# Ids of one-hot features spread by TensorE instead of by broadcast DMA, and one feature alone with four pairs

## The diff under test

The ids of all nine one-hot features are loaded once, 9 x 512, and converted to 16-bit floating point. For features 0 to 4 TensorE multiplies them with a selector (`pick`), which writes the ids of one feature to all partitions in PSUM, and ScalarE copies them to `ids_sb`. The ids of features 5 to 8 still come by one broadcast DMA, issued behind table 4. One feature is worked alone instead of three, and four pairs instead of three follow; tables 1 and 2 are now loaded whole. The load of the dense features is issued behind table 3 instead of table 5. The order of the first items of TensorE follows the new units. The diff:

```diff
--- before.py
+++ after.py
@@ -23,7 +23,7 @@
 
 
 
-N_ALONE = 3
+N_ALONE = 1
 UNITS = [[n] for n in range(N_ALONE)] + [[n, n + 1] for n in range(N_ALONE, N_ONEHOT, 2)]
 LAST_UNIT = len(UNITS) - 1
 
@@ -54,11 +54,16 @@
 Q_PER_GROUP = Q // GROUPS_PER_TILE
 
 
-IDS_PIECES = [(0, 1), (1, N_ALONE), (N_ALONE, N_ONEHOT)]
-
-
-FIRST_ITEMS = [("unit", 0), ("unit", 1), ("unit", 2), ("single",), ("unit", 3), ("group", 0, 1), ("dense",), ("unit", 4),
-               ("group", 1, 1), ("group", 2, 1), ("unit", 5)]
+IDS_PIECES = [(0, 1), (1, 3), (3, 5)]
+IDS_BY_DMA = (5, 9)
+
+
+FIRST_ITEMS = [("unit", 0), ("unit", 1), ("single",), ("unit", 2), ("group", 0, 1), ("dense",), ("unit", 3),
+               ("group", 1, 1), ("group", 2, 1), ("unit", 4)]
+
+SPREADS_BEHIND = {("unit", 0): (2,)}
+IDS_COPIES = {0: (2,)}
+DENSE_BEHIND, IDS_BEHIND = 3, 4
 UNITS_ITEM = {u: FIRST_ITEMS.index(("unit", u)) for u in range(len(UNITS))}
 
 
@@ -138,6 +143,9 @@
         single_rows = sb("single_rows", [P, TILES, DIM])
         rows = sb("rows", [P, ROWS_RING, DIM])
         dense_sb = sb("dense_sb", [P, TILES, DIM])
+        oh_ids_i = sb("oh_ids_i", [N_ONEHOT, BATCH], mybir.dt.int16)
+        oh_ids = sb("oh_ids", [N_ONEHOT, BATCH], f16)
+        pick = sb("pick", [N_ONEHOT, N_ONEHOT, P], f16)
         ids_sb = sb("ids_sb", [P, N_ONEHOT, BATCH], mybir.dt.int16)
         table = sb("table", [ROW_PARTS, TABLE_RING, ROWS_PER_PART, DIM])
         table_hi = sb("table_hi", [ROW_PARTS, SPLIT_RING, ROWS_PER_PART, DIM], f32r)
@@ -174,10 +182,16 @@
             return ids_sb[0:ROW_PARTS, UNITS[u][0]:UNITS[u][-1] + 1, :].rearrange("p f b -> p (f b)")
 
 
+        def ids_out(piece):
+            first, end = IDS_PIECES[piece]
+            return xps[:, 2:2 + end - first] if piece % 2 else gps[:, 0:end - first]
+
+
         high = mps[0:ROW_PARTS].rearrange("p h c -> p (h c)")
 
         gidx_loaded, dense_loaded = sem("gidx_loaded"), sem("dense_loaded")
-        ids_loaded = [sem(f"ids_loaded{i}") for i in range(len(IDS_PIECES))]
+        oh_ids_loaded, oh_ids_ready, pick_ready = sem("oh_ids_loaded"), sem("oh_ids_ready"), sem("pick_ready")
+        ids_spread, ids_ready, ids_loaded = sem("ids_spread"), sem("ids_ready"), sem("ids_loaded")
         table_loaded = [sem(f"table_loaded{i}") for i in range(TABLE_RING)]
         half_loaded = [sem(f"half_loaded{n}") for n in range(N_ALONE)]
         half_hi, half_lo = sem("half_hi"), sem("half_lo")
@@ -281,12 +295,6 @@
         def _(sp):
             sp.dma_start(gidx[:], gather_ids).then_inc(gidx_loaded, 16)
             sp.wait_ge(gidx_loaded, 16)
-            def load_ids(piece):
-                first, end = IDS_PIECES[piece]
-                sp.dma_start(ids_sb[:, first:end, :], onehot_ids[first:end].rearrange("f b -> (f b)").unsqueeze(0).to_broadcast(
-                    [P, (end - first) * BATCH])).then_inc(ids_loaded[piece], 16)
-
-            load_ids(0)
             for n in range(N_ONEHOT):
                 r = n % TABLE_RING
                 if n >= TABLE_RING:
@@ -299,11 +307,11 @@
                 else:
                     sp.dma_start(table[0:ROW_PARTS_MAIN, r], rows_of[0:ROW_PARTS_MAIN]).then_inc(table_loaded[r], 16)
                     sp.dma_start(table[ROW_PARTS_MAIN:, r], rows_of[ROW_PARTS_MAIN:]).then_inc(table_loaded[r], 16)
-                if n == 1:
-                    load_ids(1)
-                elif n == N_ALONE:
-                    load_ids(2)
-                elif n == N_ALONE + 2:
+                if n == IDS_BEHIND:
+                    first, end = IDS_BY_DMA
+                    sp.dma_start(ids_sb[:, first:end, :], onehot_ids[first:end].rearrange("f b -> (f b)").unsqueeze(0).to_broadcast(
+                        [P, (end - first) * BATCH])).then_inc(ids_loaded, 16)
+                if n == DENSE_BEHIND:
                     sp.dma_start(dense_sb[:], dense).then_inc(dense_loaded, 16)
             sp.dma_start(wd[:], w_dense).then_inc(wd_loaded, 16)
             sp.dma_start(wp[:], w_pairs).then_inc(weights_loaded, 16)
@@ -345,6 +353,14 @@
 
         @block.scalar
         def _(act):
+            act.dma_start(oh_ids_i[:], onehot_ids).then_inc(oh_ids_loaded, 16)
+
+            def copy_ids(piece):
+                first, end = IDS_PIECES[piece]
+                act.wait_ge(ids_spread, piece + 1)
+                nc.scalar.copy(ids_sb[0:ROW_PARTS, first:end, :].rearrange("p f b -> p (f b)"),
+                               ids_out(piece)[0:ROW_PARTS].rearrange("p f b -> p (f b)")).then_inc(ids_ready, 1)
+
 
             def split_high(n):
 
@@ -386,6 +402,8 @@
 
             act.wait_ge(ones_ready, 1)
             nc.scalar.copy(warm[:], ones[:])
+            copy_ids(0)
+            copy_ids(1)
             split_high(0)
 
             before = 0
@@ -396,6 +414,8 @@
                 before = UNITS_ITEM[u]
                 for n in following:
                     split_high(n)
+                for piece in IDS_COPIES.get(u, ()):
+                    copy_ids(piece)
             copy_xps(before)
             before += 1
 
@@ -486,9 +506,14 @@
 
             dve.wait_ge(iota_made, 2)
             nc.vector.tensor_copy(row_id[:], row_id_i[:]).then_inc(row_id_ready, 1)
+            dve.wait_ge(masks_made, 1)
+            nc.vector.tensor_copy(pick[:], ident[0:N_ONEHOT, 0:N_ONEHOT].unsqueeze(2).to_broadcast(
+                [N_ONEHOT, N_ONEHOT, P])).then_inc(pick_ready, 1)
             dve.wait_ge(base_step, 5)
             dve.wait_ge(gidx_loaded, 16)
             nc.vector.tensor_scalar(row_of[:], gidx[:, TILES:], part_base[:, 0:1], None, ALU.add).then_inc(row_of_ready, 1)
+            dve.wait_ge(oh_ids_loaded, 16)
+            nc.vector.tensor_copy(oh_ids[:], oh_ids_i[:]).then_inc(oh_ids_ready, 1)
             dve.wait_ge(row_id_ready, 1)
 
             def split_low(n):
@@ -505,9 +530,10 @@
                                         ALU.subtract).then_inc(lo_ready, 1)
 
             for u, unit in enumerate(UNITS):
-                for piece, (first, _) in enumerate(IDS_PIECES):
-                    if first == unit[0]:
-                        dve.wait_ge(ids_loaded[piece], 16)
+                if unit[0] < IDS_BY_DMA[0]:
+                    dve.wait_ge(ids_ready, 1 + next(i for i, (_, end) in enumerate(IDS_PIECES) if unit[-1] < end))
+                elif unit[0] == IDS_BY_DMA[0]:
+                    dve.wait_ge(ids_loaded, 16)
                 if 0 < u < N_ALONE:
                     split_low(u)
                 width = len(unit) * BATCH
@@ -661,9 +687,24 @@
                         last = nc.tensor.transpose(home[:, 0, x * P:(x + 1) * P], rows[:, (item[1] + x) % ROWS_RING, :], ident[:])
                     last.then_inc(xps_filled, 1)
 
+            def spread_ids(piece):
+                first, end = IDS_PIECES[piece]
+                if piece >= 2:
+                    pe.wait_ge(ids_ready, piece - 1)
+                for n in range(first, end):
+                    last = nc.tensor.matmul(ids_out(piece)[:, n - first, :], pick[:, n, :], oh_ids[:], start=True, stop=True)
+                last.then_inc(ids_spread, 1)
+
+            pe.wait_ge(pick_ready, 1)
+            pe.wait_ge(oh_ids_ready, 1)
+            spread_ids(0)
+            spread_ids(1)
             pe.wait_ge(masks_made, 2)
-            for i in range(len(FIRST_ITEMS)):
+            for i, item in enumerate(FIRST_ITEMS):
                 fill_xps(i)
+                if item in SPREADS_BEHIND:
+                    for piece in SPREADS_BEHIND[item]:
+                        spread_ids(piece)
             next_item = [len(FIRST_ITEMS)]
 
             def groups(n):
```

## The program it belongs to

```python
e = jnp.stack([tbl_0[ids[:, 0]], ..., tbl_25[ids[:, 25]]], axis=1)
combined = jnp.concatenate([dense[:, None, :], e], axis=1)        # 512 x 27 x 128
inter = jnp.einsum('bfd,bgd->bfg', combined, combined)
z = jnp.concatenate([dense, inter[:, iu, ju]], axis=1)            # the 351 pairs above the diagonal
h = jnp.concatenate([z, dense], axis=1)                           # 512 x 607
h = jnp.maximum(h @ W_top1 + b_top1, 0.0)                         # 607 x 512
h = jnp.maximum(h @ W_top2 + b_top2, 0.0)                         # 512 x 256
y = h @ W_top3
```

## The kernel as it stood

| what | value |
|---|---|
| median of 3 runs (lowest to highest) | 114.67 us (113.43 to 116.74) |
| profiled execution: its time | 113.32 us |
| profiled execution: span of the core | 111.6 us |
| TensorE matmul (PE) busy | 90.2 us, 81% of the span |
| ScalarE (ACT) / VectorE (DVE) / GpSimd (POOL) busy | 44.9 / 52.7 / 69.2 us |
| moved by DMA | 12.54 MB, mean 112 GB/s |

### Its profile

How to read it: one execution, slowest core, us unless ns; L and a number is a source line. 1 busy time by engine, 2 the same in 40 slices (tenths; PEclk the granted TensorE clock), 3 DMA queues, 4 the chain that set the end, 5 groups by cost and what they waited for, 6 DMA issues and landing times.

```text
span 111.6 us, 3385 instructions
## 1 busy us (share of the span) xinstructions
PE 90.2 (81%) x1492; PEld 75.7 (68%) x1492; DVE 52.7 (47%) x106; ACT 44.9 (40%) x78; POOL 69.2 (62%) x78
## 2 busy tenths in 40 slices
PE   0019999940899999999999669999979799983992
PEld 0017766720678888898988459979968599772980
DVE  4068899872998964894004211720116311106221
ACT  5039285709943298644014401441322313322030
POOL 5777777877777776777776777677777750000000
PEclk9999999997559999999999999999999999999999
DMA  0399999999999997212222222212221120000000
GB/s 13 88 295 243 272 216 306 213 218 242 233 226 242 274 214 213 75 47 47 76 56 47 53 68 56 53 47 66 57 53 47 47 73 3 6 6 0 0 6 1
DMA packets 5503, 12.54 MB, mean 112 GB/s; under 512 B 2014, under 2 KB 2142, under 8 KB 5488
## 3 DMA queue, kind: packets, MB, share of 16 engines
q1 hardware_dynamic: 3312, 7.86, 28.2%
q0 software_dynamic: 2176, 4.46, 16.5%
HBM read 12.31 MB, written 0.00 MB: 110 GB/s over the span
## 4 chain that ended last, share of the span: by engine, by line
PE 62%; DMA 18%; DVE 7%; ACT 5%; issue 4%; SPq 2%; DVEq 0%
DMA table<-tbl 17%; PE xps L631 9%; PE mps L726 8%; PE xps L632 7%; PE xps L661 6%; PE gps L684 6%; PE xps L684 6%; PE mps L748 5%; PE gps L632 3%; PE gps L631 3%; PE mps L722 3%; PE gps L738 2%; DVE z L536 2%; ACT xt L374 2%; DVE table_lo L503 2%
## 5 line engine op out<-in xcount | busy, mean ns | idle before, releaser
L342 POOL DMA_INDIRECT rows<-sixteen_tables,row_of x64 | 63.5, 992 | 19.5 <-issue 18.6
L520 DVE TENSOR_SCALAR onehot<-ids_sb,row_id 125x512 fp32r<-125x512 int16 (+1 forms) x48 | 27.0, 625 | 3.6 <-DMA ids_sb<-onehot_ids 3.6
L631 PE MATMUL xps<-onehot,table_hi 125*128 125x256 f32 (+1 forms) x48 | 16.9, 372 | 4.9 <-DVE table_lo L503 4.9
L374 ACT COPY xt<-xps 128x512 f32<-128x512 f32 (+2 forms) x17 | 9.2, 562 | 16.9 <-PE xps L661 16.9
L632 PE MATMUL xps<-onehot,table_lo 125*128 125x256 f32 (+1 forms) x48 | 15.7, 347 | 0.0
L607 PE MATMUL xps<-onehot,table_hi 125*128 125x512 f32 x24 | 9.2, 504 | 8.0 <-DVE onehot L520 8.0
L631 PEld LDWEIGHTS xps<-onehot,table_hi 125*128 125x128 f32 x48 | 10.0, 209 | 6.5 <-DVE table_lo L503 5.1
L565 DVE TENSOR_SCALAR h<-mps,b_sb 128x128 f32<-128x128 f32 x10 | 3.5, 348 | 20.4 <-PE mps L726 13.8
L607 PEld LDWEIGHTS xps<-onehot,table_hi 125*128 125x128 f32 x24 | 5.5, 233 | 10.8 <-issue 8.8
L503 DVE TENSOR_TENSOR table_lo<-table,mps 125x1024 fp32r<-125x1024 f32 (+1 forms) x9 | 9.3, 1038 | 6.2 <-ACT mps L365 6.2
L726 PE MATMUL mps<-pairs_t,wp 117*128 117x128 f32 x72 | 10.2, 278 | 0.9 <-DVE pairs_t L551 0.9
(11 more groups left out here) (68 smaller groups left out, 110.7 us busy)
## 6 DMA issues: line engine op xcount, KB each, us to landing
table<-tbl SPq DMA_DIRECT2D x6, 480.0 KB
table<-tbl SPq DMA_DIRECT2D x6, 240.0 KB
rows<-sixteen_tables,row_of POOLq DMA_INDIRECT x64, 7.1
ids_sb<-onehot_ids SPq DMA_DIRECT2D x1, 768.0 KB, 12.3
wp<-w_pairs SPq DMA_DIRECT2D x1, 702.0 KB
wd<-w_dense SPq DMA_DIRECT2D x1, 512.0 KB, 12.9
w_sb<-w SPq DMA_DIRECT2D x1, 512.0 KB
ids_sb<-onehot_ids SPq DMA_DIRECT2D x1, 256.0 KB, 6.4
```

Source lines behind the costliest of these rows:

```text
L342: nc.gpsimd.indirect_dma_start(rows[:, c % ROWS_RING, :], None, sixteen_tables, bass.IndirectOffsetOnAxis(ap=row_of[:, c:c + 1], axis=0),) ...
L374: nc.scalar.copy(xt[:, t].rearrange("d (s q) m -> d q s m", q=Q)[:, q:q + nq, :, SIXTEEN_SLOT:SIXTEEN_SLOT + 16], home[:, 0, 0:item[2] * P ...
L520: nc.vector.tensor_scalar(onehot[:, step % ONEHOT_RING, 0:width], ids_of(u), row_id[:, k:k + 1], None, ALU.is_equal).then_inc(onehot_dve, 1)
L631: nc.tensor.matmul(o, table_hi[:, r, k, :], ids, start=(k == 0 and (x == 0 or u < LAST_UNIT)), stop=False)
```

## A guess before measuring

TensorE was taken to bound the kernel from 28.3 us on, late tables the stretch before. Earlier start 4.8 plus half pace 2.4 minus new gap 1.2 gives 6 us off 114.7: 108.7 us, range 105.5 to 112.5.

## Timing with the edit

The kernel now needs 3.8% less time.

The changed kernel took 109.8 us median of 4 runs (109.07 to 112.56), the kernel before 114.05 us on the same chip (4 runs, 113.43 to 116.74): ratio 0.9623, 95% interval 0.9509 to 0.9738. The profiled execution took 109.88 us, its span 108.1 us.

The account below looks back on a forecast made before the run.

Parts of the forecast that it names:

- TensorE is the bound from 28.3 us on: Most of the kernel: TensorE busy nearly without a break from 28.3 us to the end; only the stretch before can move.
- Table 4 lands 5 us sooner, near 20 us: Load queue in the head: 896 KB less at 163 KB per us lands table 4 about 5 us sooner than 25.05.
- Features 3 and 4 start near 23.5 us, 4.8 us sooner, and no longer at half pace, another 2.4 us: TensorE at features 3 and 4: start near 23.5 instead of 28.34 us; about 12 matmuls leave half pace, 2.4 us.
- The new gap costs 1.2 us: TensorE behind feature 0: features 1 and 2 wait until near 16 us, a gap of 2 to 3 us, charged 1.2.
- The conversions and copies end near 6 us and cost nothing: Start of the kernel: small conversions, three spreading matmuls, two ScalarE copies end before the first half table lands; no cost.
- The stages behind the last pair stay as they are: End of the kernel: the stages behind the last pair are unchanged, about 65 us of TensorE.
- The strongest rival, half pace in front of each pair, 115.5 us: New gaps before each pair bring half pace three times, 2.4 us each: about 115.5 us; chances 0.11 within 2%, 0.05 slower.

## Afterwards

### Why the prediction was right, and where its terms were off

The forecast was 108.7 us (105.5 to 112.5), faster. The change took 109.8 us against 114.05 us: direction and mechanism held, the sizes of four terms did not, all on the side of a smaller gain: 4.2 us instead of 6. (Table n is that of one-hot feature n, 0 to 8; a gap is idle time of TensorE; half pace is matmuls of 512 columns 0.43 us apart instead of 0.23.)

**The main cause.** The kernel is faster because 896 KB fewer bytes stand in the queue ahead of table 4 and 384 KB fewer ahead of table 2, so that TensorE goes through the one-hot features sooner: it starts the eight transposes in front of the last pair at 41.95 us instead of 46.31. With everything of the change kept and the old bytes put back in the queue, table 4 landed 3.2 us later than without them on that chip, the transposes started at 44.19 us, and the kernel took 112.8 us, no better than the kernel before there (112.4); with the new grouping alone and the old ids it was 44.17 us and 112.7. So neither the new source of the ids nor the grouping shows a gain by itself. The change itself was not run on that chip; its gain was 4.2 us on the first and 1.6 us on a third.

**The bytes alone are not all of the gain.** With the spread ids and the old grouping the medians were 111.0 against 112.4 us and, on the third chip, 110.0 against 111.9. But at a like mean granted clock this kernel took as long as the kernel before (109.73 to 110.76 against 109.93 to 110.94 us at 0.984), and the change did not (109.66 to 110.69 against 111.29 to 114.88 us at 0.968 to 0.970). With the old grouping features 3 and 4 wait for VectorE once the tables come sooner (its split of table 4 runs from 24.42 us, they start at 25.69); with the new one TensorE is busy with features 1 and 2 from 17.1 us on. That both parts are needed at a like clock is read from few runs, and why is argued, not shown.

**TensorE is the bound from 28.3 us on.** Right for most of it. In the changed kernel it is busy for 21.40 of 21.40 us between 20.6 and 42.0 us and for 14.00 of 14.00 up to 56 us, then for over 90% up to 95 us, and for 1.48 of the 3.80 us behind that, where it waits for ScalarE and VectorE.

**Table 4 lands 5 us sooner, near 20 us.** Too much: 21.77 us instead of 25.07 in the first traces, 3.3 us; 20.88 instead of 22.94 on another chip. Restoring the 896 KB moved the landing by 3.2 us, 280 KB per us, against the 163 that the forecast took as a mean over a stretch that had the start of the queue (a DMA share of about 0.1 up to 4 us) and the gathers in it.

**Features 3 and 4 start near 23.5 us, 4.8 us sooner, and no longer at half pace, another 2.4 us.** The half pace term came out to a tenth: up to the transposes behind it their pair took 9.81 us before (28.34 to 38.15) and 7.38 us after (26.40 to 33.78), 2.43 us less. The start did not: 26.40 us, 1.94 us sooner. By the later landing alone it would have been about 25 us (an estimate: 21.77 and the 3.25 us that the split took before; VectorE ended it at 25.1); the rest is that TensorE was still busy with features 1 and 2.

**The new gap costs 1.2 us.** This term was mis-sized as well. The forecast saw the gap (2 to 3 us; measured 3.18) and said that the clock may fall there. It fell to 0.53 of full speed from 17.1 to 20.6 us, the lower of its two levels, 1.2 GHz, for most of that window, after TensorE had stood idle. Measured at the transposes in front of the last pair, 46.31 us before and 41.95 after, the gain was 4.36 us; with the other terms as forecast, 4.8 + 2.4, the charge comes to 2.8 us. Two things made TensorE late there: 1.7 us of half pace, shown by the run in which the gap was filled with added matmuls whose result is not used (the pair took 7.26 instead of 8.96 us), and about 1 us that the pair started at 17.08 us and not near 16. The late table 4 would have cost about 1.5 of the 2.8 us even without them, so the charge for the gap and the error of the landing are not to be added. The Trainium skill, "TensorE: Matmul & The Clock Gate", section "What's actually happening", says that TensorE's clock stands at a throttled level by default and that activity releases it. This case's trace agrees: the two matmuls that spread the ids of features 1 and 2, among TensorE's first, take 1.05 us, two like them at 13.30 us take 0.60 us, and behind the gap the pair's matmuls went from half to full pace at 20.5 us, with TensorE busy since 17.08. The clock rows do not show the first of these: they stand at 1.00 there.

**The conversions and copies end near 6 us and cost nothing.** Nearly: the second copy ended at 6.49 us, the split of the first half table began at 6.39, and the first feature's matmuls started at 7.11 us, against 7.96 before.

**The stages behind the last pair stay as they are.** By the time from the eight transposes to the end, off by 0.85 us in the profiled execution (65.3 us before, 66.15 after): the clock fell again, behind the short waits for the last pairs, and 24 matmuls took 4.31 instead of 2.68 us. The forecast had no term for that.

**The strongest rival, half pace in front of each pair, 115.5 us.** It did not come: half pace came with one pair only. TensorE had no gap in front of the others. Its sum is a little off as well: three times 2.4 us against the 6 us of gain is 115.9.

**The size of the gain.** It hangs on how long the kernel before waits for table 4. In the trace that the forecast rests on it landed at 25.07 us and the gap of 4.90 us was followed by half pace; there the change won 4.2 us. On the third chip it landed at 22.94 us, the gap was 2.74 us with no half pace behind it, the transposes in front of the last pair started at 41.79 us, no later than in the change (41.99), and the medians are 1.6 us apart. The forecast took one trace for the kernel; that its size fits the first chip is in part luck. How much of the difference between chips is the transfers and how much the clock of the runs is not settled.

### What to carry to other kernels

Bytes that a DMA replicates to all partitions are paid for in the queue as written: of the 1152 KB of broadcast from 9 KB of ids, 384 KB held table 2 back by 2.4 us and 896 KB table 4 by 3.2 us, and a few small matmuls and copies in an idle stretch of TensorE and ScalarE replaced 640 KB of them here. Once the loads are quicker, see which engine the work waits for next: here it was VectorE until the grouping was changed too. When a change closes one gap of TensorE, look for the gap that it opens, and charge it with its idle time and with the half pace that may follow. Before the size of a gain is forecast from a gap in one trace, see in a second one whether the gap is always that long.

### What the runs showed of the hardware that was not expected

- The clock falls in single executions, not in every one of a kernel. On one chip 2 of 29 runs of the kernel before had a mean granted clock of 1.0 (108.06 and 108.69 us) and others down to 0.912 (118.43 us); the kernel with spread ids alone had 1.0 in 3 of 8 runs, 107.88 to 108.77 us. At that clock the two are the same, so what the spread ids won there by median came with less time at half pace. The length of a gap does not settle it: half pace came with the matmuls behind gaps of 2.60, 2.98, 3.18, 3.21 and 4.90 us, and not behind gaps of 1.99, 2.02 and 2.74 us.
- In traces of five versions half pace also set in at 97 to 102 us, among waits of 1.06 and 0.6 to 0.8 us, and cost the 24 first-layer matmuls there 1.3 to 2.5 us (3.94 to 5.13 us in the chains, against 2.68). The same waits had no half pace behind them in the two traces of the kernel before and in the other trace of the change, where it came at 61 us instead.
- GpSimd issues a gather every 1.25 us from 60 us on (0.94 us busy, 0.30 us between), within some hundredths, in all nine traces. The last was issued at 90.40 us in the kernel whose gap was filled with added matmuls. Its rows were used at 94.55 us, after a wait of 1.34 us, and the kernel before at full clock, which issued its last at 90.51 us, used its rows at 94.08 us without a wait that the trace names. So a shorter head should buy little more until the gathers are quicker, which no run tested. The Trainium skill, "DMA: Bandwidth & Descriptors", section "Issuing engines are not separate DMA queues", says that transfers of all issuing engines interleave on the same 16 DMA engines. The trace agrees: in the head of the changed kernel, from 14 to 25 us, the queue of the tables took 75.3% of the time of the 16 engines and that of the gathers 24.0%.
